# Two attention stages of a decoder run as one pipeline, with part of the per-group order moved, on one Trainium2 core

### Which function is being tuned?

```python
x = x + _L0_attn_ref(_layernorm(x), ...)     # 16 heads of 16, rope on q and k, biases      stage a0
x = x + _L0_xattn_ref(_layernorm(x), ctx)    # "entangled" cross attention, one head        stage b0
x = x + _L0_ffn_ref(_layernorm(x), ...)      # routed ffn with 8 low-rank experts           stage c0
x = x + _L1_attn_ref(_layernorm(x), ...)     # 16 heads of 16, no bias                      stage a1
x = x + _L1_xattn_ref(_layernorm(x), ctx, ctx, mask, ...)  # 16 heads, masked, with biases  stage a2
x = x + _L1_ffn_ref(_layernorm(x), ...)      # ternary weights, gelu, inner layer norm      stage d1

def _L1_attn_ref(q, W_query, W_key, W_val, W_out):
    Q, K, V = (jnp.einsum('bsd,hdk->hbsk', q, W) for W in (W_query, W_key, W_val))
    attn = jax.nn.softmax(norm * jnp.einsum('hbqk,hbnk->hbqn', Q, K), axis=-1)
    return jnp.einsum('hbqv,hve->bqe', jnp.einsum('hbqn,hbnv->hbqv', attn, V), W_out)
```

### Which lines change?

The calls for a1 and a2 become one call of `attention_stage` with a list of two `AttentionLayer` objects. Group numbers run from -2 to 32; `at(w)` says to which layer a group belongs and its number there. The schedule has straight code for groups -2 to 2, a loop for 3 to 10, straight code for 11 to 18, a loop for 19 to 26, and straight code for 27 to 32. a2's weights and mask are loaded at the start of the call, and its weights are split on ScalarE and VectorE in groups 1 and 2; its context transposes, projections and norms for the first groups run while a1's last groups are under way. Row maxima have a bf16 tile for a1 and an fp32 tile for a2. Three more things move, in all calls of `attention_stage`, a0 included:

- The norm's moments are taken four groups ahead (before: three), later in the group, and GpSimd's rstd for it in the second half. In a0 the scaling `(x - mean) * rstd` of groups 2 and later goes from VectorE (`dve_normalise`) to ScalarE (`act_normalise`, `rstd * x + offset`), with the offset `-mean * rstd` made by GpSimd (`pool_offset`).
- On VectorE `low_q` comes earlier and `take_v` ahead of the queries; on ScalarE `take_v` or `high_q` comes ahead of `out_high`, and in a0 `high_k` ahead of `out_high`.
- The slots in which the following stage's weights are made ready are moved: b0's folds come earlier within the last groups of a0, and d1's absolute values and its eight quantising passes start two groups earlier and are spread over four groups (one pass in every fourth slot).

```diff
+        if slot == 2:
             self.wait_in(pe)
             pe.wait_ge(*free[0])
             self.fold(pe, banks[0], 0)
-        if slot == STEPS - 1:
+        if slot == STEPS - 2:
             pe.wait_ge(*free[1])
             self.fold(pe, banks[1], 1)
-        if slot == STEPS:
+        if slot == STEPS - 1:
...
+        self.first = NG - 5
...
+        n, rest = divmod(slot - STEPS - 3, 4)
+        if slot == STEPS + 1:
+            self.levels(dve, banks[1])
+        elif rest == 0 and 0 <= n < 2 * len(self.pieces):
+            self.quantise(dve, n // 2, n % 2 == 1)
...
+class AttentionLayer:
+
+
+    def __init__(self, norm, wt, context=None, mask_dram=None, rope=False, k_bias=False, vo_bias=False):
+        self.norm, self.wt, self.context, self.mask_dram = norm, wt, context, mask_dram
+        self.cross, self.rope, self.k_bias, self.vo_bias = context is not None, rope, k_bias, vo_bias
+        self.scaled_q = rope or self.cross
+        self.xT_hi, self.xT_lo = [norm.hi, norm.hi], [norm.lo, norm.lo]
+        self.kvT_hi, self.kvT_lo = self.xT_hi, self.xT_lo
...
         for G in range(-2, 3):
             group(G, G % 2)
-        with eng.Fori(1, (NG - 4) // 2) as i:
-            group(i * 2 + 1, 1)
-            group(i * 2 + 2, 0)
-        for G in range(NG - 3, NG + 1):
-            group(G, G % 2)
+        for n in range(len(layers)):
+            in_loop[0] = n
+            with eng.Fori(1, (NG - 6) // 2) as i:
+                group(i * 2 + (n * NG + 1), 1)
+                group(i * 2 + (n * NG + 2), 0)
+            for G in range((n + 1) * NG - 5, (n + 1) * NG + (3 if n + 1 < len(layers) else 1)):
+                group(G, G % 2)
+
+    def at(w):
+
+        n = min(max(w // NG, 0), len(layers) - 1) if isinstance(w, int) else in_loop[0]
+        return layers[n], w - n * NG
...
+            if second is not None:
+                sp.dma_start(mask_u8[:], second.mask_dram).then_inc(mask_in, 16)
+                second.wt.load(sp)
+                second.context.load_first(sp)
+                sp.wait_ge(second.wt.w_ok, len(second.wt.pieces))
                 following.load(sp)
-                if next_context is not None:
-                    next_context.load_first(sp)
+                second.context.load_rest(sp, ctx_full)
...
-                if b == 0 and inside(G + 3) and not at_first(G, -2):
-                    norm.pool_rstd(pool, G + 3)
+                if rope and b == 1 and inside(G + 1):
+                    low_k(G + 1, 1 - parity)
+                if b == 1 and inside(G + 4):
+                    lay, n = at(G + 4)
+                    lay.norm.pool_rstd(pool, n)
+                    if x_dram is not None:
+                        lay.norm.pool_offset(pool, n)
...
+                if at_first(G, -1):
+                    high_q(0)
+                    masked_k(0, odd, 0)
+                    masked_k(0, odd, 1)
+                    if takes_v(0):
+                        take_v(0, odd)
+                elif inside(G + 1):
+                    if takes_v(G + 1):
+                        take_v(G + 1, odd)
+                    else:
+                        high_q(G + 1)
                 if inside(G - 1):
                     out_high((G - 1) * PAIR + 1, G - 1, 1)
...
+                if rope and inside(G + 1):
+                    high_k(G + 1, odd)
                 if inside(G):
                     out_high(G * PAIR, G, 0)
                 piece(G, 5)
-                if rope and inside(G + 1):
-                    high_k(G + 1, odd)
...
+                if x_dram is not None and inside(G + 3) and not at_first(G, -2):
+                    first.norm.act_normalise(act, G + 3)
                 piece(G, 7)
+                second_weights(G, 1)
...
         def _(dve):
             def moments_of(w):
+                lay, n = at(w)
                 if x_dram is not None and isinstance(w, int) and w < 2:
                     dve.wait_ge(x_first if w == 0 else x_second, 16)
                 elif x_dram is not None and isinstance(w, int):
                     dve.wait_ge(x_rest, 16 * (X_LOADS - 1))
-                norm.dve_moments(dve, w)
+                if lay is not first:
+                    dve.wait_ge(out_free, n + 1)
+                if x_dram is not None and (not isinstance(n, int) or n > 2):
+                    dve.wait_ge(first.norm.link, n * LN_LINKS)
+                    dve.wait_ge(first.norm.offset_ok, n - 2)
+                lay.norm.dve_moments(dve, n)
...
                         scaled_key(G + 1)
+                        low_q(G + 1, odd, 0)
                     else:
+                        low_q(G + 1, odd, 0)
                         low_k(G + 1, odd)
-                if inside(G + 3) and not at_first(G, -2):
-                    moments_of(G + 3)
...
+                if x_dram is None and inside(G + 1) and not at(G + 1)[0].cross:
+                    take_v(G + 1, odd)
+                if inside(G + 2) and at(G + 2)[0].scaled_q:
                     scaled_query(G + 2)
-                if x_dram is None and not cross and inside(G + 1):
-                    take_v(G + 1, odd)
+                if x_dram is not None and at_first(G, -2):
+                    normalise_x(1)
                 if inside(G):
                     normalise(G * PAIR)
                 piece(G, 5)
-                if cross and inside(G + 2):
-                    dve.wait_ge(ctx_hi, G + 3)
+                if inside(G + 2) and at(G + 2)[0].cross:
+                    dve.wait_ge(ctx_hi, at(G + 2)[1] + 1)
                     dve.tensor_tensor(cT_lo[:], chunked(FB), f32(cT_hi[:]), ALU.subtract).then_inc(ctx_lo, 1)
-                if inside(G + 3) and not at_first(G, -2):
-                    norm.dve_normalise(dve, G + 3)
+                if x_dram is None and inside(G + 3) and not at_first(G, -2):
+                    normalise_x(G + 3)
+                if inside(G + 4) and not (x_dram is not None and at_first(G, -2)):
+                    moments_of(G + 4)
...
             def second_half(G, parity):
+                late = inside(G) and at(G)[0].cross
                 if inside(G):
                     scores(G, 1, parity)
                     turn(G * PAIR)
+                if second is not None and at_first(G, NG - 2):
+                    pe.wait_ge(max_ok, step(G, 1, NQ))
+                    second.wt.wait_split(pe)
+                    value_bias(S1[NQ - 1])
                 piece(G, 4)
-                if cross and inside(G + 2):
+                turned_context = inside(G + 2) and at(G + 2)[0].cross
+                if late and turned_context:
                     context_transposes(G + 2, parity)
                 if inside(G):
                     shift_scores(G, 1)
+                if not late and turned_context:
+                    context_transposes(G + 2, parity)
...
-        norms = [GroupNorm(nm, name, x_res, consts, ln_buffers[n % 2], on_act=name == "d1") for n, name in enumerate(names)]
-        done = attention_stage(nc, "a0", None, norms[0], norms[1], consts, L0_attn, L0_xattn, spare(), rope=True, vo_bias=True, next_two=True,
-                        x_dram=a["x"], constants=constants, next_context=contexts[0])
+        norms = [GroupNorm(nm, name, x_res, consts, ln_buffers[n % 2], on_act=name in ("a0", "d1")) for n, name in enumerate(names)]
+        first_layer = [AttentionLayer(norms[0], L0_attn, rope=True, vo_bias=True)]
+        done = attention_stage(nc, "a0", None, first_layer, norms[1], consts, L0_xattn, spare(), next_context=contexts[0], next_two=True,
+                               x_dram=a["x"], constants=constants)
         front_nm = Names(nc, ExitStack(), "c0_front")
         front = RoutedFront(front_nm, L0_ffn, consts["ident"])
         done = entangled_stage(nc, "b0", done, norms[1], norms[2], consts, contexts[0], L0_xattn, L0_ffn, front)
@@ -2196,10 +2319,10 @@
         front_nm.ctx.close()
         done.sems += front_nm.sems
         done.sem_ctx.enter_context(front_nm.sem_ctx)
-        done = attention_stage(nc, "a1", done, norms[3], norms[4], consts, L1_attn, L1_xattn, spare(),
-                               next_context=contexts[1])
-        done = attention_stage(nc, "a2", done, norms[4], norms[5], consts, L1_xattn, L1_ffn, spare(), context=contexts[1],
-                        mask_dram=a["mask"], k_bias=True, vo_bias=True, next_two=True)
+        second_layer = [AttentionLayer(norms[3], L1_attn),
+                        AttentionLayer(norms[4], L1_xattn, context=contexts[1], mask_dram=a["mask"], k_bias=True, vo_bias=True)]
+        done = attention_stage(nc, "a1", done, second_layer, norms[5], consts, L1_ffn, spare(), raw=Arena(*even).sb([P, KC, 4 * D]),
+                               next_two=True)
```

More of the change, by code:

```diff
@@ L486, in act_slot @@
             self.split_high(act, banks, 0)
-        if slot in (STEPS, STEPS + 1):
-            act.wait_ge(self.folded, slot - STEPS + 1)
-            self.split_high(act, banks, slot - STEPS + 1)
```

(76 more changed lines are left out.)

275 lines of the change are left out of this document (139 added, 136 removed).

### What does the profiler show before the change?

One profiled execution on the slowest core, in us unless ns is written; L12 is line 12 of the kernel. 1 busy time (PEld: TensorE's weight loads), 2 busy tenths in 40 slices (PEclk: granted clock), 3 DMA queues, 4 the chain that ended last, 5 costly groups with the idle time before them and its releaser, 6 DMA issues. The chain is left out here.

```text
span 1402.9 us, 40489 instructions
## 1 busy us (share of the span) xinstructions
PE 1298.8 (93%) x14996; PEld 1165.9 (83%) x14996; DVE 975.4 (70%) x2447; ACT 812.0 (58%) x1613; POOL 452.8 (32%) x550
## 2 busy tenths in 40 slices
PE   4999999889989999998999999779999998699997
PEld 4888888689979999998888888657888887589987
DVE  5788888556665455554877787557777776668885
ACT  2677776445655454544766766536666666346562
POOL 2212212022222121111000000035555554468884
PEclk9999999989999999999999999989999999899999
DMA  6000000031100000001000000020000000000000
GB/s 230 2 3 0 0 0 2 2 111 38 37 27 6 1 0 0 1 1 54 2 2 1 0 0 1 1 77 17 18 15 15 15 15 1 2 23 23 30 31 31
DMA packets 16771, 29.31 MB, mean 21 GB/s; under 512 B 3648, under 2 KB 7744, under 8 KB 16288
## 3 DMA queue, kind: packets, MB, share of 16 engines
q1 hardware_dynamic: 16672, 27.97, 6.0%
HBM read 23.77 MB, written 4.19 MB: 20 GB/s over the span
## 5 line engine op out<-in xcount | busy, mean ns | idle before, releaser
L796 ACT ACTIVATE a_probs<-a_S 128x512 f32<-128x512 f32 x384 | 205.2, 603 | 93.1 <-PE a_S L1193 52.7
L963 DVE TENSOR_REDUCE a_row_max<-a_S 128x4 bf16<-128x512 f32 (+1 forms) x384 | 245.6, 682 | 14.5 <-PE a_S L1140 13.9
L176 POOL TENSOR_TENSOR all_var_eps<-all_moments,all_ln_eps 128x2 f32<-128x2 f32 x96 | 26.8, 279 | 505.4 <-DVE all_moments L171 504.3
L752 POOL TENSOR_TENSOR a_shifts<-a_add_mask,a_row_max 128x512 bf16<-128x512 bf16 x128 | 133.0, 1062 | 115.7 <-DVE a_row_max L963 114.6
L1205 PE MATMUL a_AV<-a_probs,a_v_pad 128*32 128x128 f32 x3072 | 106.3, 280 | 14.4 <-issue 7.4
L1149 PE MATMUL a_S<-a_qm_hi,all_odd_split 32*128 32x256 f32 x1536 | 95.9, 305 | 11.0 <-DVE a_row_max L963 6.3
L1205 PEld LDWEIGHTS a_AV<-a_probs,a_v_pad 128*32 128x32 f32 x3072 | 80.2, 111 | 28.4 <-issue 8.8
L801 ACT ACTIVATE a_av_raw<-a_AV 128x512 f32<-128x512 f32 x96 | 57.4, 598 | 77.9 <-PE a_AV L1205 77.8
L1149 PEld LDWEIGHTS a_S<-a_qm_hi,all_odd_split 32*128 32x128 f32 x1536 | 70.9, 187 | 31.8 <-issue 19.7
L806 ACT ACTIVATE all_odd_split<-a_AV 128x256 fp32r<-128x256 f32 x96 | 36.9, 384 | 96.5 <-PE a_AV L1218 96.5
L104 PE MATMUL c_OUT<-all_odd_split,c_h_hi 128*128 128x256 f32 x512 | 90.5, 277 | 0.9 <-DVE all_x_res L1840 0.9
(11 more groups left out here) (292 smaller groups left out, 3939.1 us busy)
## 6 DMA issues: line engine op xcount, KB each, us to landing
all_cx<-in_ctx_turned SPq DMA_DIRECT2D x16, 256.0 KB, 2.7
all_cx<-in_ctx SPq DMA_DIRECT2D x16, 256.0 KB, 2.7
out_x<-all_x_res SPq DMA_DIRECT2D x16, 256.0 KB, 2.0
all_x_res<-in_x SPq DMA_DIRECT2D x7, 512.0 KB, 8.0
b_routed_wi<-in_L_ffn_wi_W SPq DMA_DIRECT2D x1, 1024.0 KB, 5.2
b_routed_wo<-in_L_ffn_wo_W SPq DMA_DIRECT2D x1, 1024.0 KB, 7.6
all_even_weights<-in_L_ffn_W_fc SPq DMA_DIRECT2D x1, 1024.0 KB, 5.2
all_even_weights<-in_L_ffn_W_proj SPq DMA_DIRECT2D x1, 1024.0 KB, 6.9
```

The costliest lines, as they stand in the source:

```text
L752: pool.tensor_tensor(shifts[:, j], add_mask[:], row_max[:, j, :].rearrange("p (h o) -> p h o", o=1).to_broadcast([P, QH, P]), ALU.subtract ...
L796: act.activation(probs[:, b * NQ + j, :], S2[j][:], ACT.Exp, scale=DH ** -0.5).then_inc(exp_ok, 1)
L963: dve.tensor_reduce(row_max[:, j, :], S1[j][:].rearrange("p (h k) -> p h k", h=QH), AXX, ALU.max).then_inc(max_ok, 1)
```

### How fast was the old version?

| | us |
|---|---|
| median of 3 runs | 1402.38 |
| lowest and highest | 1401.49 to 1403.49 |
| profiled execution, its own time | 1404.72 |
| span of its trace | 1402.9 |
| busy in the span: PE, DVE, ACT, POOL | 1298.8, 975.4, 812.0, 452.8 |

### What was expected?

TensorE was taken to bound the kernel where the change acts. Turn -25, a2's end -3, a0's end -2, a0's scaling -2, splits and meeting orders +3 gave -29 us, about 1373 us, range 1363 to 1386.

### Did it help?

New time over old: 0.9692, so faster.

The changed kernel takes 1359.55 us (median of 6 runs, 1358.29 to 1364.14) beside 1402.93 us for the kernel before on the same chips: a ratio of 0.9692, 95% interval 0.967 to 0.9715, or 43 us less. The prediction was 1373 us with a range of 1363 to 1386: the direction is right, the gain is half as large again as forecast, and the time lies under the range.

The account below looks back on a forecast made before the run.

Parts of the forecast that it names:

- the turn: Between a1 and a2, 880 to 960 us: a1's drain and a2's fill run beside full groups, 25 us less.
- splits and for the meeting of two orders: Splits of a2's weights in groups 1 and 2, and waits where the two layers' orders meet: together perhaps 3 us more.
- The ends of a0 and a2: Earlier folds at a0's end may give 2 us; spread quantising passes at a2's end give an estimated 3 us.
- The orders in steady groups: In a0's steady part, PE idles only 5.3 us of 200 while VectorE works 169.95: 2 us back at most.
- the scaling's move to ScalarE: In a0's steady part, two scalings a group go from VectorE to ScalarE: 2 us back at most.
- The guess of ScalarE's exponentials falling behind other work in every group: In 48 groups, 0.8 us more each costs 38 us, ending at about 1412 us; chance of slower 0.05.

### Why was the prediction right about the turn and wrong about the size?

The main cause of the outcome is two causes of equal size. Running a1 and a2 as one pipeline is worth 22.0 us: with the two split in two calls again, and every moved order kept, the kernel took 1381.53 us beside 1359.55 us. The moved orders are worth 21.8 us: that same kernel beside the 1403.37 us of the kernel before. The forecast of 29 us less gave the first 22 us and the second 7, so the missing 14 us are the moved orders'.

- **The turn: right.** It was put at 25 us, from 59.48 us of PE work in 80 us at clock 0.89, with 3 us against it for splits and for the meeting of two orders, net 22. From a1's last exponential to a2's first the kernel before takes 35.1 us, the changed one 7.1 us, 28.0 us less. Beside the kernel with two calls, a1's own stretch takes 3.1 us more and the way to it 1.7 us more. So the turn gave 3 us more than its sum and the costs were nearer 5 us than 3; that both net figures are 22 is partly luck. The Trainium skill (Perfetto Trace Analysis, Optimization Strategy) says that a kernel whose most-contended engine changes over time may gain by interleaving such regimes; here TensorE stayed the busiest engine through the turn (59.48 of 80 us, VectorE 47.95), so that condition was not met, and laying one stage's drain over the next one's fill gave 28.0 us all the same.
- **The ends of a0 and a2: roughly right.** They were put at 2 and 3 us. b0's first matmul follows a0's last exponential after 12.5 us instead of 14.1, and a2's last two groups begin 17.8 and 18.1 us after the ones ahead of them instead of 20.3 and 18.4, but d1's first matmul then follows a2's last exponential after 11.2 us instead of 9.7. No run put the folds or the quantising passes back, so it is not shown that these gave it.
- **The orders in steady groups: wrong, and the step that failed.** The prediction weighed the orders of a0 by VectorE's load (169.95 of 200 us), priced the scaling's move to ScalarE at 2 us at most, and gave a1 nothing. In the runs the scaling is worth nothing in steady groups: with it back on VectorE a0's groups take 14.62 us, as they do with it on ScalarE. What a0's groups gained (14.95 to 14.61 us) is a short wait that the trace before already showed: PE's scores waited 2.8 us in 200 for GpSimd's low part of k and 1.1 us for row maxima. With ScalarE's high part of k alone put back behind the high part of the heads, the groups take 14.93 us and the stage 4.8 us more, of the 8.3 us that a0 gained. What a1's groups gained (15.31 to 14.70 us) is the queries' wait for VectorE's low part of the norm, 5.7 us in 200 before. The moments, and one of the two low parts of q, no longer stand in front of it: with either move undone the groups stay at 14.7 us, with both undone they take 15.33 us and the stage 9.1 us more (some 3 us of this are lost again in a1 by the merging, so that a1 gained 6.1 us in all). PE's idle time in the steady windows, 5.3 us of 200 in a0 and 6.2 in a1, pointed at both; the mistake was to ask what the engine with the highest load but PE's would give, not which instruction ended each of PE's waits. It was no strict bound: a1's groups gained 0.61 us each, 8.0 us in 200, since PE's busy time for a group fell too, from 14.83 to 14.67 us.
- **The start: not priced.** a0's first exponential comes 7.7 us earlier. Putting the moments back alone costs 3.9 us of that, the value bias alone 1.7 us and the scaling alone 1.7 us; the three come near the whole, but were not undone together. With the moments and a1's and a2's low parts of q back the start is 1.2 us longer than with the moments back, though a0's code is the same, so these shares are rough. Before, the moments of group 2 waited 2.33 us on VectorE for a transfer, ahead of the low part for which PE waited 2.93 us.
- **What the change lost: not seen.** a2's groups went from 17.21 to 18.00 us, 4.0 us over the stage after the gain at its end. With the moments back alone they take 17.34 us, with the low parts of q back alone 17.64 us, with both back 17.36 us. The changed kernel with the moments back took 1356.9 us and the one with the low parts of q back 1354.36 us, beside 1359.55 us for the whole change: with one of the two moves in place, the other gives a1 nothing and costs a2 4.1 us (the low parts of q) or 8.5 us (the moments, which give 3.9 us at the start). The guess of ScalarE's exponentials falling behind other work in every group, 38 us, did not come about: PE waits for exponentials 0.6 us in 200 of a2, and not at all in 200 of a1.

What stays open: the first exponential of a1 comes some 3 us later after c0 than before (PE waits 3.0 us for VectorE's low part of k there, where it waited 0.9 us), which splitting the calls takes back; putting the moments back takes most of it back, with 2.1 us of that wait left. Which step delays it was not tried.

### What carries over to other kernels?

Where one software pipeline drains and the next fills with independent work, price the seam by the matmuls in it at full clock; that sum held within 3 us in this one case. For moved orders, list the waits of the limiting engine in each stage, however short, and ask of each moved instruction whether it stood in front of what ends one of them: 0.4 us a group over 16 groups is 6 us, and a move that frees one half of a group loads the other, where another stage of the same code may wait. Two moves that cover the same wait do not add up, so undo them together before saying that neither mattered.

### What did the runs show of the hardware that was not expected?

A short idle of TensorE at the start costs twice, by itself and by slower matmuls behind it. From 20 to 40 us, windows of the kernel before and of the kernel after:
```profile
20.00:40.00 20.00, 14.12 (x116) 12.45 (x114) 10.58 (x27) 7.47 (x14) 5.33 (x6) 0.83 0.30 100
```
```profile
20.00:40.00 20.00, 18.07 (x243) 15.78 (x245) 16.36 (x42) 14.06 (x27) 6.13 (x11) 1.00 0.27 89
```
PE sat idle for 2.93 us and again for 2.95 us in that stretch before, and the granted clock was 0.50, the lower of its two levels, behind each of them (from 25 to 28 us, and from 35.5 to 38 us); the eight matmuls of the value bias took 2.79 us there and 1.89 us in the changed kernel. After the change the longest wait there is 1.2 us and the clock stays at 1.00. The Trainium skill (TensorE: Matmul & The Clock Gate, What's actually happening) describes the two levels, 1.2 and 2.4 GHz, set by how busy the engine has been; the trace agrees in that the lower one, 0.50, shows here right behind the two idles.

The same VectorE instruction took up to twice as long in a2 after its move. The low parts of q in a2's steady part, of the kernel before and of the kernel after (the three figures are the shortest, the median and the longest, in ns):
```profile
L1006 DVE SCALAR_TENSOR_TENSOR a_qm_lo<-a_q,all_head_mask,a_qm_hi x24: 743/745/748, 961.4 to 1151.3; 128x512 fp32r<-128x512 f32 x24
L1088 DVE SCALAR_TENSOR_TENSOR a_qm_lo<-a_q,all_head_mask,a_qm_hi x22: 739/1104/1627, 927.1 to 1109.3; 128x512 fp32r<-128x512 f32 x22
```
With the moments and the low parts of q both put back they take 742 to 747 ns again. The slow ones all run beside a GpSimd instruction, but so do the fast ones of the changed kernel, so the cause stays open. It is not what a2's groups lost most by: with the moments alone put back the low parts stay as slow (735 to 1635 ns), while a2's groups take 17.34 us.

The short waits that repeated in every group were no lack of buffers: the Trainium skill (Perfetto Trace Analysis, Optimization Strategy) gives too few buffers as a possible cause of a gap that repeats, and here an order of instructions on another engine was the cause in a0 (0.32 us a group) and in a1 (0.6 us a group): the runs that brought the waits back moved instructions and changed no buffer.
